# State-space layer with a mixture of experts: routing of a token tile in single steps between other work of VectorE, and the last tile's in eleven pieces

## The chip, the cores and the metric

The kernel runs on one core of one Trainium2 chip. A core has five engines, each with an instruction stream of its own: PE (TensorE, matrix products), DVE (VectorE), ACT (ScalarE), POOL (GpSimd, which here issues the indirect DMAs) and SP (SyncE, which issues the other DMAs). The metric is the time of one execution on the device in microseconds (us). It is the median of three runs.

## What is computed

4096 tokens of 256 values pass through one layer in two parts, each ended by a normalization. With `x` the tokens:

```python
xs, z = x @ W_in.T                       # 512 + 512 columns
xc = silu(causal_conv4(xs) + conv_b)
a  = softplus((xc @ W_x.T)[:, :32] @ W_dt.T + b_dt)
x1 = layernorm(2 * x + (xc * a * silu(z)) @ W_out.T)

s  = sigmoid(x1 @ gate_w.T)              # 16 experts in 4 groups
# keep the 2 groups whose best two (s + bias) sum highest, then the 4 best experts there
w  = 2.5 * s[chosen] / sum(s[chosen])
y  = sum over chosen e of w_e * ((silu(x1 @ Wg_e.T) * (x1 @ Wu_e.T)) @ Wd_e.T)
y  = y + (silu(x1 @ Ws_g.T) * (x1 @ Ws_u.T)) @ Ws_d.T      # shared expert
out = layernorm(2 * x1 + y)
```

## The kernel before

**Two stages.** The first runs over eight token tiles of 512 tokens (`t` is the tile, in four blocks of 128). For each tile PE makes the input products (`x_proj`, `z_proj`, line 678 and on), the product for dt (`dt_in`, `dt_out`), the output projection (`out_proj`, L739, or `out_proj_by_pairs`, L750, which takes the four chunks of the product `m` in two pairs as they come), the transposes of the normalized rows (`transposes`, L759), the gate's products (`gate`, L773) and the shared expert's (`shared_up` with lines 678 to 680, `shared_down`, L821). DVE makes the convolution's taps (L1359), the softplus in two halves (L1381, L1385), the norm (`norm_in` L1404 and L1409, `layer_norm` L1414 to L1421 with `inverse_root`, a chain of ten steps of 4 values per partition), the low parts of the weights (`weights_low`, L1397, twelve pieces), the shared activation (L1433), the residual (L1440), and the routing of the tile before: `gate_logits` (L1459), `route` (scores and group sums, L1466 to L1476), `pick` (the kept groups and the four best, L1483 to L1495), `choose` (the choice `sel`, with ties in order, L1500 to L1509, and the weights and slots, L1512 to L1523) and `place` (the row that each token gets with each expert, L1532 to L1545). `place` needs counts that PE makes from `sel` (`ranks`, L802, L805). A routing step works on 64 values per partition. Between two steps of which one needs the other stands a wait on a semaphore (`step`).

ACT normalizes (L1097), and makes the exponentials and logarithms. POOL makes the gate product `m` (L620, `gate_product`) and sends each token's row to the buffer of its experts (`send`, L628): 16 indirect DMAs per tile, for tile `t - 2` in tile `t`.

The second stage takes the sorted rows in 36 quads of four row tiles of 128. In each, PE turns the rows (`turn_x`, L933), multiplies by the expert's gate and up weights (`gate_up`, L949 to L951), turns the activation (`turn_act`, L959) and multiplies by the down weights (`down`, L973 to L975); ACT writes the results (L1243) and POOL sends them to `y_buf`, four indirect DMAs per quad (`send_results`, L670). Quads 0 to 11 are listed in a first table (`first_table`, made in tile 6 while its norm is under way), from the tokens of tiles 0 to 3; quads 12 to 35 in a second (`second_sizes`, `second_rows`, `table_out(1)`), which needs the counts of the last tile. Rows of an expert that no token fills get pad rows, from SP (`pads`, L459), before quad 12 is loaded (`load_tiles`, L532).

**What sets the order.** Each engine's stream is written out by hand, one `tile(t)` function per engine for tiles 1 to 6 and straight code for tile 7, in which the shared expert of tile 6 still runs and quad 0 begins. An engine runs its stream in order; `at_least(engine, name, n)` makes it wait until the semaphore has the value, and is left out where the engine is known to have waited for as much already. Four numbers say behind which quad the last tile's routing stands (`LATE_GATE, LATE_RANKS, LATE_SENDS, LATE_TABLE`): at the end of each quad DVE calls `late(q)`, behind `act_low`. `PADS_AT` gives the quad behind whose load each of the four groups' pads are issued. `PIECES_OF` says which weight pieces a tile makes.

## Time and profile before

| | |
|---|---|
| time, median of three runs (range) | 575.88 us (575.15 to 576.76) |
| the profiled execution | 575.87 us, of which its span is 574.1 us |
| granted clock of PE, mean over the span | 0.976 |
| busy share: PE, DVE, ACT, POOL | 91%, 76%, 65%, 58% |
| first stage, about | 0 to 307 us |
| quads, about | 307 to 541 us |

Times in the rows are microseconds from the start of the span. Each row of a timeline is an instruction, or several of one line in a row; in brackets stands how long the engine was idle before, and what released it. Matmuls overlap the next one's start, so a duration is not the time to the next row. "issue" means that the engine waited for nothing that the profile shows. DMAs issued by POOL appear there as DMA_INDIRECT rows of about a microsecond, the time that POOL takes to write the descriptors; the transfer runs behind.

### The profile page before, as it was taken

Reading aid. Unit: us, or ns where it says so; the run is one execution under the profiler, and the core shown is the slowest. Engines: PE = TensorE matmul, PEld = TensorE weight load, DVE = VectorE, ACT = ScalarE, POOL = GpSimd, SP = SyncE. Lnnn points to the kernel's source line nnn. Section 1 sums busy time; section 2 is a strip of 40 time slices with the busy share of each in tenths; the row PEclk is TensorE's granted clock in tenths of the full one; section 3 lists DMA queues with packets and bytes.
Section 4 is the critical chain, followed back from the end, with each engine's and each line's share of the span. In section 5 each row is a group of like instructions: output and inputs, shape, how many; then the busy total and the mean of one; then the engine's idle time right before and its main releaser. Section 6 shows DMA issues by size and latency. Waiting matters only on the chain.

```text
span 574.1 us, 11734 instructions
## 1 busy us (share of the span) xinstructions
PE 525.3 (91%) x3133; PEld 445.9 (78%) x3133; DVE 435.7 (76%) x1114; ACT 374.8 (65%) x962; POOL 333.0 (58%) x368
## 2 busy tenths in 40 slices
PE   5898899899999999999859898979999999999893
PEld 5687576677867778676658788979999999998782
DVE  4896799998999999999895577533544448897776
ACT  4694858668486683855723575756877777776643
POOL 3503102276575766856576667777777765766730
PEclk9999899999999999999989999998999999999897
DMA  7993303233142422313596657886666789995796
GB/s 180 311 280 122 120 38 118 78 135 131 66 152 79 155 100 92 131 50 115 186 389 228 227 158 219 272 260 197 208 218 196 221 318 306 317 300 173 270 397 236
DMA packets 70726, 111.21 MB, mean 194 GB/s; under 512 B 12708, under 2 KB 54053, under 8 KB 70152
## 3 DMA queue, kind: packets, MB, share of 16 engines
q1 hardware_dynamic: 53880, 71.37, 39.4%
q0 software_dynamic: 13056, 35.68, 16.7%
q10 hardware_dynamic: 3728, 3.42, 1.8%
q8 instruction: 29, 0.48, 0.4%
q14 instruction: 33, 0.27, 0.2%
HBM read 61.77 MB, written 50.74 MB: 196 GB/s over the span
## 4 chain that ended last, share of the span: by engine, by line
DVE 31%; PE 29%; issue 15%; DMA 11%; ACT 5%; POOL 5%; SPq 3%; ACTq 0%; POOLq 0%; DVEq 0%
DVE xc L1359 6%; DMA y_buf<-y_out,y_ids 4%; PE psum L739 4%; PE psum L949 3%; PE psum L951 3%; PE psum L950 3%; DVE sp L1381 3%; PE psum L933 3%; DMA y_in<-y_buf 2%; POOL x_buf L628 2%; DVE m L1385 2%; PE psum L959 2%; DMA tiles_in<-x_buf 2%; PE psum L678 2%; PE psum L679 2%
## 5 line engine op out<-in xcount | busy, mean ns | idle before, releaser
L628 POOL DMA_INDIRECT x_buf<-row,row_id x128 | 131.5, 1027 | 63.3 <-issue 35.9
L670 POOL DMA_INDIRECT y_buf<-y_out,y_ids x96 | 95.6, 996 | 44.4 <-issue 23.8
L620 POOL TENSOR_TENSOR m<-xc,zs 128x512 f32<-128x512 f32 x32 | 41.5, 1316 | 89.5 <-DVE shift L1421 43.2
L949 PE MATMUL psum<-ew_gu_hi,t_hi 128*128 x288 | 84.7, 294 | 0.0
L951 PE MATMUL psum<-ew_gu_hi,t_lo 128*128 x288 | 81.6, 283 | 0.0
L950 PE MATMUL psum<-ew_gu_lo,t_hi 128*128 x288 | 81.6, 283 | 0.0
L1359 DVE SCALAR_TENSOR_TENSOR xc<-psum,cw_taps,xc 128x511 f32<-128x511 f32 (+2 forms) x96 | 71.6, 747 | 7.8 <-ACT halo_x L1059 5.6
L1749 DVE TENSOR_TENSOR e_act<-g_act,psum 128x512 f32<-128x512 f32 x36 | 24.7, 686 | 45.3 <-ACT g_act L1228 42.9
L949 PEld LDWEIGHTS psum<-ew_gu_hi,t_hi 128*128 128x128 f32 x288 | 55.4, 193 | 0.2 <-issue 0.2
L950 PEld LDWEIGHTS psum<-ew_gu_lo,t_hi 128*128 128x128 f32 x288 | 55.4, 192 | 0.0
L678 PE MATMUL psum<-x_hi,win_hi 128*128 128x512 f32 x128 | 53.9, 421 | 1.5 <-issue 1.5
L951 PEld LDWEIGHTS psum<-ew_gu_hi,t_lo 128*128 128x128 f32 x288 | 55.2, 192 | 0.0
L739 PE MATMUL psum<-wout,m 128*128 128x256 f32 x224 | 50.2, 383 | 2.6 <-DVE m L1385 1.9
L680 PE MATMUL psum<-x_hi,win_lo 128*128 128x512 f32 x128 | 51.1, 399 | 0.0
L679 PE MATMUL psum<-x_lo,win_hi 128*128 128x512 f32 x128 | 50.9, 398 | 0.0
L1740 DVE TENSOR_TENSOR t_lo<-psum,t_hi 128x512 fp32r<-128x512 f32 x72 | 46.3, 683 | 6.0 <-ACT t_hi L1222 6.0
L739 PEld LDWEIGHTS psum<-wout,m 128*128 128x128 f32 x224 | 42.0, 190 | 10.7 <-DVE m L1385 5.3
L973 PE MATMUL psum<-ew_d_hi,a_hi 128*128 x144 | 44.4, 309 | 4.9 <-ACT tiles_in L1243 2.3
L1222 ACT ACTIVATE t_hi<-psum 128x512 fp32r<-128x512 f32 x72 | 39.2, 603 | 11.7 <-PE psum L933 11.5
L670 POOL DMA_INDIRECT y_buf<-y_in,y_ids x40 | 39.4, 986 | 12.2 <-issue 9.7
L1754 DVE TENSOR_TENSOR a_lo<-psum,a_hi 128x512 fp32r<-128x512 f32 x36 | 24.8, 690 | 28.0 <-ACT a_hi L1235 28.0
L1243 ACT ACTIVATE y_out<-psum,y_w 128x256 f32<-128x256 f32 x96 | 37.5, 478 | 11.6 <-DMA y_buf<-y_out,y_ids 7.9
(244 smaller groups left out, 1368.5 us busy)
## 6 DMA issues: line engine op xcount, KB each, us to landing
tiles_in<-x_buf SPq DMA_DIRECT2D x144, 144.0 KB
y_in<-y_buf SPq DMA_DIRECT2D x32, 512.0 KB, 6.3
xT<-in_x_T SPq DMA_DIRECT2D x8, 512.0 KB, 3.9
xtok<-in_x_tok SPq DMA_DIRECT2D x8, 512.0 KB
gu_hi_buf<-w_hi_now SPq DMA_DIRECT2D x8, 512.0 KB, 2.9
out_dram<-res ACTq DMA_DIRECT2D x6, 512.0 KB, 8.5
x_buf<-pad_row SPq DMA_DIRECT2D x17, 144.0 KB
raw_gu<-in_wg_T SPq DMA_DIRECT2D x16, 128.0 KB, 3.4
```

The lines of the kernel that those rows point to most:

```text
L628: nc.gpsimd.indirect_dma_start(out=x_buf, out_offset=bass.IndirectOffsetOnAxis(ap=row_id[t % ROWS][:, b, k:k + 1], axis=0), in_=row[t % RO ...
L670: nc.gpsimd.indirect_dma_start(out=y_buf, out_offset=bass.IndirectOffsetOnAxis(ap=y_ids[:, q % IDS, i:i + 1], axis=0), in_=y_sent[:, i, :] ...
L678: pe.matmul(o, w_hi, v_hi, start=start, stop=False)
L679: pe.matmul(o, w_hi, v_lo, start=False, stop=False)
L680: return pe.matmul(o, w_lo, v_hi, start=False, stop=stop)
L739: mm = pe.matmul(o, m[:, c, b * P:(b + 1) * P], wout[:, c, :], start=c == 0, stop=c == KI - 1)
L949: pe.matmul(o, t_hi[par][:, k, r], w_hi, start=k == 0, stop=False)
L950: pe.matmul(o, t_hi[par][:, k, r], w_lo, start=False, stop=False)
L951: mm = pe.matmul(o, t_lo[par][:, k, r], w_hi, start=False, stop=k == KD - 1)
L973: pe.matmul(o, a_hi[:, r], w_hi, start=True, stop=False)
L1359: V.scalar_tensor_tensor(xc[:, c, d:T], psum[:, x_bank(c), 0:T - d], taps[:, c, HALO - d:HALO - d + 1], xc[:, c, d:T], ALU.mult, ALU.add). ...
L1740: V.tensor_tensor(t_lo[par][:, k, :], x_turned(q, k), f32(t_hi[par][:, k, :]), ALU.subtract) \
```

## The change

In tiles 1 to 6 DVE no longer runs `route`, `pick` and `choose` of the tile before in one piece behind the norm. `route` is cut in seven functions, `pick` in seven, `choose` in twelve, `place` in four, and their steps stand one by one between the taps of the convolution, the halves of the norm and the steps of the inverse root. The wait that stood behind each step now stands ahead of the step that uses it (`mark` counts, `seen` waits). The weights and slots of a choice move to the start of the next tile, between the two halves of the residual; the weight pieces move behind the last convolution of the same tile. Tile 7 has the same steps in an order of its own, and the norm stands there as soon as its projection is there.

On PE, `out_proj_by_pairs` is used in all tiles, `x_proj(t + 1, 0)` stands ahead of `dt_out`, and the first half of `shared_down(t - 1)` (in tile 7 all of it) ahead of `transposes(t)`. ACT has the gate's exponential ahead of the second logarithm. The last tile's routing in quads 0 to 6 is cut in eleven pieces at two places of each quad, ahead of `act_low` (`late_first`) and behind it (`late_last`), with ranks and the second table's product a quad sooner; the pads are issued a quad sooner each. POOL's stream is the same.

```diff
-        LATE_GATE, LATE_RANKS, LATE_SENDS, LATE_TABLE = 0, 3, 3, 6
+        LATE_GATE, LATE_RANKS, LATE_SENDS, LATE_TABLE = 0, 2, 3, 5
         SETTLED = 5
-        PADS_AT = (9, 10, 11, 11)
+        PADS_AT = (8, 9, 10, 10)
         HALO_STEPS = 5
...
             def tile(t):
+                x_proj(t + 1, 0)
                 dt_out(t, range(0, 2))
                 if t > 1:
                     shared_down(t - 2, range(2, SUB))
-                    gate_turn(t - 1)
-                x_proj(t + 1, 0)
-                if t == 1:
-                    gate_turn(t - 1)
+                gate_turn(t - 1)
                 x_proj(t + 1, 1)
-                if t < WARM_TILES:
-                    z_proj(t + 1, 0)
+                z_proj(t + 1, 0)
                 dt_out(t, range(2, KI))
-                if t >= WARM_TILES:
-                    z_proj(t + 1, 0)
                 shared_up(t - 1, 0)
                 if t > 1:
                     ranks(t - 2, t)
                 x_proj(t + 1, 2)
-                out_proj(t)
+                out_proj_by_pairs(t)
                 z_proj(t + 1, 1)
                 x_proj(t + 1, 3)
                 shared_up(t - 1, 1)
                 z_proj(t + 1, 2)
                 z_proj(t + 1, 3)
+                shared_down(t - 1, range(0, 2))
                 transposes(t)
                 dt_in(t + 1)
-                shared_down(t - 1, range(0, 2))
                 gate(t)
 
             def spin(n, bank=SPARE_BANK):
...
             at_least(pe, "table_done", 2)
             turn_x(0, 0)
             shared_up(t - 1, 1)
+            shared_down(t - 1)
             transposes(t)
-            shared_down(t - 1)
             ranks(t - 1, t)
             gate_up(0, 0, tile_experts(0))
             gate(t)
...
                 log_part(t, range(0, 2))
                 conv_in(t + 1, range(0, 2))
                 abs_part(t, range(2, KI))
+                gate_exp(t - 1)
                 log_part(t, range(2, KI))
-                gate_exp(t - 1)
                 if t < 2:
                     weights_high(PIECES_OF[t][0])
...
+            def mark(ins, name):
+
+                counted[name] += 1
+                ins.then_inc(s[name], 1)
+
+            def seen(name, but=0):
+
+                dve.wait_ge(s[name], counted[name] - but)
+
+            def root_bits(v, half_bits, name):
+                seen(name)
+                mark(V.tensor_scalar(half_bits, v.bitcast(I32), 1, None, ALU.arith_shift_right), name)
...
+            def choose_ties(t):
+                seen("route_step")
+                mark(V.scalar_tensor_tensor(posn[:, :, :], posn[:, :, :], float(TOP), equal[:, :, :],
+                                            ALU.is_le, ALU.mult), "route_step")
...
             def tile(t, more=True):
-                softplus(t, 0)
-                if t > 1:
-                    residual(t - 2)
-                gate_logits(t - 1)
-                conv(t + 1, 0)
-                softplus(t, 1)
-                if t > 1:
-                    place(t - 2)
-                conv(t + 1, 1)
-                conv_halo(t + 1, 0)
+                n, r, p = t + 1, t - 1, t - 2
+                placed = p >= 0
+                if placed:
+                    weigh_chosen(p)
+                    slot_chosen(p)
+                    residual_half(p, 0)
+                    weight_sum(p)
+                    slots_to_rows(p)
+                    weight_guard(p)
+                    weight_norm(p)
+                    residual_half(p, 1)
+                    weights_to_rows(p)
+                    gate_logits(r)
+                softplus_sum(t, 0)
+                if not placed:
+                    gate_logits(r)
+                softplus_product(t, 0)
+                conv(n, 0)
+                softplus_sum(t, 1)
+                gate_one(r)
+                softplus_product(t, 1)
+                gate_score(r)
+                conv_tap(n, 1, 1)
+                if placed:
+                    place_rank(p)
+                gate_biased(r)
+                conv_tap(n, 1, 2)
+                if placed:
+                    place_rows(p)
+                group_pairs(r)
+                conv_tap(n, 1, 3)
+                if placed:
+                    place_top(p)
+                group_sums(r)
+                conv_halo(n, 0)
+                if placed:
+                    place_ids(p)
+                group_score(r)
                 if t < 2:
                     weights_low(PIECES_OF[t][0])
-                shared_act(t - 1, 0)
-                conv(t + 1, 2)
-                norm_in(t, range(0, 1))
+                shared_act(r, 0)
+                conv_tap(n, 2, 1)
+                group_compare(r)
+                conv_tap(n, 2, 2)
+                group_ties(r)
+                conv_tap(n, 2, 3)
+                group_better(r)
+                norm_sum(t, 0)
+                group_rank(r)
+                norm_stats(t, 0)
+                group_cap(r)
                 if t == TABLE_TILE:
                     first_table()
-                elif t > 2:
-                    for i in PIECES_OF[t - 1]:
-                        weights_low(i)
-                norm_in(t, range(1, 2))
-                layer_norm(t)
-                conv(t + 1, 3)
-                conv_halo(t + 1, 1)
+                norm_sum(t, 1)
+                pick_kept(r)
+                norm_stats(t, 1)
+                pick_top(r)
+                for b in range(SUB):
+                    norm_mean(t, b)
+                choose_compare(r)
+                norm_var(t)
+                choose_place(r)
+                root_bits(var[:, :], half_bits[:, :], "norm_step")
+                choose_above(r)
+                root_guess(rstd[:, :], half_bits[:, :], "norm_step")
+                choose_order(r)
+                root_z(var[:, :], **root)
+                choose_ties(r)
+                root_h(**root_of)
+                choose_sel(r)
+                root_once(**root_of)
+                root_h(**root_of)
+                root_series(root_z_[:, :], root_h_[:, :], "norm_step")
+                root_series_end(root_z_[:, :], root_h_[:, :], "norm_step")
+                root_last(**root)
+                norm_shift(t)
+                shared_act(r, 1)
+                conv(n, 3)
+                conv_halo(n, 1)
                 if t < 2:
                     weights_low(PIECES_OF[t][1])
-                shared_act(t - 1, 1)
-                route(t - 1)
-                pick(t - 1)
+                else:
+                    for i in PIECES_OF[t]:
+                        weights_low(i)
                 x1T_low(t)
                 if t < 2:
                     weights_low(PIECES_OF[t][2])
-                dt_low(t + 1)
                 if more:
                     x_low(t + 2)
-                choose(t - 1)
+                dt_low(n)
                 if t < 2:
                     weights_low(PIECES_OF[t][3])
 
...
+            def late_first(q):
+                if q == LATE_GATE + 1:
+                    group_compare(NT - 1)
+                    group_ties(NT - 1)
+                    group_better(NT - 1)
+                    group_rank(NT - 1)
+                    group_cap(NT - 1)
+                    pick_kept(NT - 1)
+                if q == LATE_GATE + 2:
+                    fill_rows(NT - 1)
+                if q == LATE_RANKS + 1:
+                    place(NT - 1)
+                if q == LATE_TABLE - 1:
+                    second_starts()
+                if q == LATE_TABLE:
+                    second_experts()
+                if q == LATE_TABLE + 1:
+                    table_out(1)
+
+            def late_last(q):
                 if q == LATE_GATE:
                     route(NT - 1)
                 if q == LATE_GATE + 1:
-                    pick(NT - 1)
-                if q == LATE_GATE + 2:
+                    pick_top(NT - 1)
                     choose(NT - 1)
-                if q == LATE_RANKS:
-                    place(NT - 1)
-                if q == LATE_TABLE - 2:
+                if q == LATE_RANKS + 1:
                     second_sizes()
                 if q == LATE_TABLE - 1:
                     second_rows()
-                if q == LATE_TABLE:
-                    table_out(1)
 
             def sums(q, part):
 
...
             t = NT - 1
             table_out(0)
-            residual(t - 2)
-            place(t - 2)
-            softplus(t, 0)
-            gate_logits(t - 1)
-            softplus(t, 1)
-            for i in PIECES_OF[TABLE_TILE - 1]:
-                weights_low(i)
-            route(t - 1)
-            shared_act(t - 1, 0)
-            pick(t - 1)
-            norm_in(t, range(0, 2))
-            layer_norm(t)
-            shared_act(t - 1, 1)
+            r, p = t - 1, t - 2
+            weigh_chosen(p)
+            slot_chosen(p)
+            residual_half(p, 0)
+            place_rank(p)
+            weight_sum(p)
+            place_rows(p)
+            slots_to_rows(p)
+            weight_guard(p)
+            place_top(p)
+            residual_half(p, 1)
+            weight_norm(p)
+            softplus_sum(t, 0)
+            weights_to_rows(p)
+            softplus_product(t, 0)
+            place_ids(p)
+            gate_logits(r)
+            softplus_sum(t, 1)
+            gate_one(r)
+            softplus_product(t, 1)
+            gate_score(r)
+            shared_act(r, 0)
+            gate_biased(r)
+            group_pairs(r)
+            group_sums(r)
+            group_score(r)
+            group_compare(r)
+            norm_sum(t, 0)
+            group_ties(r)
+            norm_stats(t, 0)
+            group_better(r)
+            norm_sum(t, 1)
+            group_rank(r)
+            norm_stats(t, 1)
+            group_cap(r)
+            for b in range(SUB):
+                norm_mean(t, b)
...
+            choose_order(r)
+            root_once(**root_of)
+            choose_ties(r)
+            root_h(**root_of)
+            choose_sel(r)
+            root_series(root_z_[:, :], root_h_[:, :], "norm_step")
+            weigh_chosen(r)
+            root_series_end(root_z_[:, :], root_h_[:, :], "norm_step")
+            slot_chosen(r)
+            root_last(**root)
+            weight_sum(r)
+            norm_shift(t)
             at_least(dve, "w_stored", 16 * PIECES)
             for k in range(KD):
                 turned_low(0, 0, k)
-            choose(t - 1)
+            weight_guard(r)
+            slots_to_rows(r)
+            weight_norm(r)
+            weights_to_rows(r)
             x1T_low(t)
-            place(t - 1)
-            residual(t - 1)
+            place(r)
+            residual(r)
```

The functions in the diff that are not shown hold one step each (`seen`, then `mark` around an instruction that stood in `route`, `pick`, `choose`, `place` or `inverse_root` before), as `choose_ties` does.

DVE, tile 4, the norm from its statistics (`BN_STATS`, `BN_AGGR`) into the inverse root, before:

```order
L1409 BN_STATS stats<-xtok 128x6 x2
L1414 BN_AGGR mv<-stats 128x2 x4
L1418 TENSOR_SCALAR var<-mv 128x4
L1338 TENSOR_SCALAR half_bits<-var 128x4
L1339 TENSOR_SCALAR rstd<-half_bits 128x4
L1340 SCALAR_TENSOR_TENSOR root_z<-var,rstd 128x4
L1341 TENSOR_TENSOR root_h<-root_z,rstd 128x4
L1342 SCALAR_TENSOR_TENSOR root_z<-root_h,root_z 128x4
L1344 SCALAR_TENSOR_TENSOR rstd<-root_h,rstd 128x4
```

Each of these rows but the statistics needs the one before it.

The same engine and place after, from the four best of the pick (`MAX top`) on:

```order
L1564 MAX top<-picked 128x8 x4
L1444 BN_AGGR mv<-stats 128x2 x4
L1578 TENSOR_TENSOR equal<-picked,top 128x64
L1579 TENSOR_TENSOR above<-picked,top 128x64
L1449 TENSOR_SCALAR var<-mv 128x4
L1583 SCALAR_TENSOR_TENSOR posn<-block_start,equal 128x64
L1324 TENSOR_SCALAR half_bits<-var 128x4
L1588 TENSOR_REDUCE nabove<-above 128x4
L1328 TENSOR_SCALAR rstd<-half_bits 128x4
L1592 TENSOR_TENSOR posn<-posn,nabove 128x64
L1332 SCALAR_TENSOR_TENSOR root_z<-var,rstd 128x4
L1597 SCALAR_TENSOR_TENSOR posn<-posn,equal 128x64
```

Between any two steps of the root stands now a step of the choice (`equal`, `above`, `posn`, `nabove`), which stood behind `x_lo` before.

PE, tile 7, from the end of the shared expert's gate and up products of tile 6 (`wsgu`) to the ranks, before:

```order
L680 MATMUL psum<-x1T_hi,wsgu_lo 128x512
L759 MATMUL psum<-ident,row1 128x128 x8
L821 MATMUL psum<-wsd,sh 128x256 x8
L802 MATMUL psum<-sel_5,tri 128x80
L805 MATMUL psum<-sel_5,ones 128x64
```

The transposes wait for ACT's normalized rows, and everything below them waits with them.

The same engine and place after:

```order
L678 MATMUL psum<-x1T_hi,wsgu_lo 128x512
L805 MATMUL psum<-wsd,sh 128x256 x8
L744 MATMUL psum<-ident,row1 128x128 x8
L786 MATMUL psum<-sel_5,tri 128x80
L789 MATMUL psum<-sel_5,ones 128x64
```

The eight products of the shared expert's second product (`wsd,sh`) moved from behind the transposes (`ident,row1`) to ahead of them.

## Rows read from the trace of the kernel before

**Rows 1.** Windows: start:end, length, busy us by engine, PE clock, DMA share, GB/s.

```profile
172.69:207.81 35.12, 34.75 (x155) 25.97 (x154) 33.26 (x92) 23.60 (x43) 23.61 (x27) 1.00 0.33 114
...
300.21:306.61 6.40, 6.40 (x30) 5.59 (x30) 3.69 (x14) 1.19 (x2) 4.88 (x6) 0.70 0.75 282
...
386.93:395.30 8.37, 8.37 (x49) 8.37 (x50) 2.07 (x3) 4.14 (x15) 6.24 (x8) 0.65 0.71 231
395.30:400.91 5.61, 5.61 (x50) 5.61 (x49) 2.58 (x4) 4.54 (x16) 4.39 (x5) 1.00 0.49 163
```

**Rows 2.** DVE timeline, tile 4: start, us, line, out<-in, count, [idle <-releaser].

```profile
178.72 1.22 DVE L1381 SCALAR_TENSOR_TENSOR sp<-psum,sp 128x1024 f32<-128x1024 f32 x1
...
189.00 1.21 DVE L1397 TENSOR_TENSOR ew_d_lo<-raw_d,w_hi_now 128x1024 fp32r<-128x1024 f32 x1
...
194.18 0.16 DVE L1421 SCALAR_TENSOR_TENSOR shift<-mv,rstd 128x4 f32<-128x4 f32 x1
...
197.51 0.18 DVE L1466 TENSOR_SCALAR sfc<-score 128x64 f32<-128x64 f32 x1
...
199.41 0.22 DVE L1483 TENSOR_TENSOR above<-gsc 128x64 f32<-128x64 f32 x1
199.55 0.22 DVE L1484 TENSOR_TENSOR posn<-gsc 128x64 f32<-128x64 f32 x1
199.80 0.22 DVE L1485 TENSOR_TENSOR posn<-posn,before 128x64 f32<-128x64 f32 x1
...
201.04 0.41 DVE L1495 MAX8 top<-picked 128x8 f32<-128x16 f32 x4
...
204.66 0.22 DVE L1500 TENSOR_TENSOR above<-picked,top 128x64 f32<-128x64 f32 x1
...
206.02 0.22 DVE L1509 TENSOR_TENSOR sel<-posn,above 128x64 bf16<-128x64 f32 x1
```

**Rows 3.** PE timeline, end of tile 4, same columns.

```profile
196.64 1.09 PE L759 MATMUL psum<-ident,row 128*128 128x128 f32 x8
...
201.00 1.89 PE L821 MATMUL psum<-wsd,sh 128*128 128x256 f32 x8
```

**Rows 4.** PE timeline, last token tile.

```profile
279.45 0.50 PE L678 MATMUL psum<-x1T_hi,wsgu_hi 128*128 128x512 f32 x1 [0.91 <-DVE res L1440]
...
287.00 3.72 PE L750 MATMUL psum<-wout,m 128*128 128x256 f32 x16 [0.19 <-DVE m L1385]
...
300.21 1.97 PE L759 MATMUL psum<-ident,row 128*128 128x128 f32 x8 [5.82 <-ACT row L1097]
301.97 4.65 PE L821 MATMUL psum<-wsd,sh 128*128 128x256 f32 x16
```

**Rows 5.** DVE timeline, norm of the last token tile.

```profile
292.65 0.69 DVE L1404 SCALAR_TENSOR_TENSOR xtok<-xtok,psum 128x512 f32<-128x512 f32 x1
...
297.89 0.16 DVE L1421 SCALAR_TENSOR_TENSOR shift<-mv,rstd 128x4 f32<-128x4 f32 x1
```

**Rows 6.** POOL timeline, sends of tokens (x_buf) and of results (y_buf).

```profile
285.77 2.05 POOL L628 DMA_INDIRECT x_buf<-row,row_id  x1 [0.16 <-issue]
...
327.37 0.96 POOL L628 DMA_INDIRECT x_buf<-row,row_id  x1 [0.30 <-issue]
332.15 1.00 POOL L670 DMA_INDIRECT y_buf<-y_out,y_ids  x1 [3.82 <-ACT y_out L1243]
334.67 1.01 POOL L670 DMA_INDIRECT y_buf<-y_out,y_ids  x1 [1.52 <-issue]
...
455.62 0.98 POOL L670 DMA_INDIRECT y_buf<-y_in,y_ids  x1 [0.30 <-issue]
```

**Rows 7.** PE timeline, three places in the quads.

```profile
356.52 0.66 PE L959 MATMUL psum<-ident,e_act 128*128 128x128 f32 x4 [2.61 <-DVE e_act L1749]
...
386.93 1.97 PE L933 MATMUL psum<-ident,tiles_in 128*128 128x128 f32 x8 [3.45 <-DMA tiles_in<-x_buf]
...
469.50 1.09 PE L933 MATMUL psum<-ident,tiles_in 128*128 128x128 f32 x8 [1.07 <-DMA tiles_in<-x_buf]
```

More of the change, by code:

```diff
@@ L1478, in pick, with gate_one, gate_score, gate_biased @@
-            def pick(t):
+            def gate_one(t):
+                dve.wait_ge(s["gate_exp"], t + 1)
+                mark(V.tensor_scalar(flat(sfc[:, :, :]), flat(score[:, :, :]), 1.0, None, ALU.add), "route_step")
+            def gate_score(t):
+                seen("route_step")
+                mark(V.reciprocal(flat(score[:, :, :]), flat(sfc[:, :, :])), "route_step")
+            def gate_biased(t):
+                seen("route_step")
+                mark(V.tensor_tensor(sfc[:, :, :], score[:, :, :],
+                                     gbias[:, :].unsqueeze(1).to_broadcast([P, SUB, E]), ALU.add), "route_step")
@@ L1483, in pick @@
-                step(V.tensor_tensor(ca, other, one, ALU.is_gt), t, False)
-                step(V.tensor_tensor(cb, other, one, ALU.is_equal), t)
-                step(V.tensor_tensor(cb, cb, before[:, :, :].unsqueeze(1).to_broadcast([P, SUB, NG, NG]), ALU.mult), t)
-                step(V.tensor_tensor(ca, ca, cb, ALU.add), t)
-                step(V.tensor_reduce(g1[:, :], ca.rearrange("p b g k -> p (b g) k"), axis=AX_X, op=ALU.add), t)
-                step(V.tensor_scalar(gcap[:, :], g1[:, :], GROUPS_KEPT - 0.5, -CAP_STEP, ALU.subtract, ALU.mult), t)
+                seen("route_step")
@@ new lines, in group_compare, with group_ties, group_better @@
+                mark(V.tensor_tensor(cmp_a, other, one, ALU.is_gt), "route_step")
+                mark(V.tensor_tensor(cmp_b, other, one, ALU.is_equal), "route_step")
+            def group_ties(t):
+                seen("route_step")
+                mark(V.tensor_tensor(cmp_b, cmp_b, before[:, :, :].unsqueeze(1).to_broadcast([P, SUB, NG, NG]),
+                                     ALU.mult), "route_step")
+            def group_better(t):
+                seen("route_step")
+                mark(V.tensor_tensor(cmp_a, cmp_a, cmp_b, ALU.add), "route_step")
@@ new lines, in pick_top, with pick, choose_compare @@
+                    mark(V.max(top8[:, b, :], picked[:, b, :]), "route_step")
+            def pick(t):
+                group_compare(t)
+                group_ties(t)
+                group_better(t)
+                group_rank(t)
+                group_cap(t)
+                pick_kept(t)
+                pick_top(t)
+            def choose_compare(t):
+                fourth = top8[:, :, TOP - 1:TOP].to_broadcast([P, SUB, E])
+                seen("route_step")
+                mark(V.tensor_tensor(equal[:, :, :], picked[:, :, :], fourth, ALU.is_equal), "route_step")
+                mark(V.tensor_tensor(above[:, :, :], picked[:, :, :], fourth, ALU.is_gt), "route_step")
@@ L1518, in choose, with weight_guard, weight_norm, weights_to_rows @@
+            def weight_guard(t):
+                seen("route_step")
+                mark(V.tensor_scalar(wsum[:, :], wsum[:, :], 1e-20, None, ALU.add), "route_step")
+            def weight_norm(t):
+                seen("route_step")
+                mark(V.reciprocal(nabove[:, :], wsum[:, :]), "route_step")
+            def weights_to_rows(t):
                 at_least(dve, f"sent{t % ROWS}", 16 * SUB * TOP * (t // ROWS))
-                step(V.scalar_tensor_tensor(row[t % ROWS][:, :, D:D + E], wsel[:, :, :], SCALE,
+                seen("route_step")
+                mark(V.scalar_tensor_tensor(row[t % ROWS][:, :, D:D + E], wsel[:, :, :], SCALE,
@@ L1639, in first_tile @@
                 V.tensor_tensor(wsgu_lo[:, :, :], wsgu_f, f32(wsgu_hi[:, :, :]), ALU.subtract).then_inc(s["wsgu_l"], 1)
-                norm_in(0, range(0, 2))
+                for h in range(2):
+                    norm_sum(0, h)
+                    norm_stats(0, h)
                 layer_norm(0)
@@ L1778, in norm @@
                 first, end = NORMS[k]
-                n, steps = end - first, NORM_STEPS * k
+                n = end - first
                 aggregate(k, range(first + aggregated, end))
                 at_least(dve, "o_agg", end)
-                V.tensor_scalar(o_var[:, 0:n], o_mv[:, 0:n, 1], EPS, None, ALU.add).then_inc(s["o_norm"], 1)
-                dve.wait_ge(s["o_norm"], steps + 1)
+                mark(V.tensor_scalar(o_var[:, 0:n], o_mv[:, 0:n, 1], EPS, None, ALU.add), "o_norm")
                 if k >= 2:
```

328 lines of the change are left out of this document (201 added, 127 removed).

## The prediction

> **What bounds the kernel now.** I read the windows first, then the timelines of DVE, PE and POOL at the places that the change touches. In the middle of the first stage PE is busy for 34.75 of the 35.12 us of a token tile, DVE for 33.26 [rows 1]. So a tile there is bound by PE, and a shorter chain on another engine can win at most the 0.37 us in between. It is otherwise at the entry to the experts. There PE waits 5.82 us for the normalized rows of the last tile, then runs its transposes in 1.97 us, where the same eight took 1.09 us in tile 4, and the shared expert's second product in 4.65 us [rows 3, 4]; the granted clock of that stretch is 0.70 [rows 1], so partly the lower of the two levels, 1.2 and 2.4 GHz, right behind the idle time. Behind that POOL decides. It waits 3.82 us for the first expert rows at 332.15, and from 334.67 to 455.62 it issues one indirect DMA each 1.27 us (95 steps), with 0.30 us between one and the next [rows 6]. PE's quads of 5.61 us are slower than POOL's four DMAs (5.1 us), but the 16 sends of the last token tile, which stand among POOL's work, put it some 20 us behind. Up to that point the end can move no further than the start of this POOL run moves.
>
> **The change, part by part.** The profiled execution took 575.87 us, 574.1 us of it its span; the median of the runs is 575.88, so the sums are made against either.
>
> 1. Routing inside the chain of tiles 2 to 6. DVE's segment from the second softplus to the norm's last step takes 194.34 - 178.72 = 15.62 us in tile 4 [rows 2]. The change takes the weight piece out (1.14 us to the next start) and puts in the score, pick and choice of the tile before: 201.45 - 197.51 = 3.94 for the first two and 206.24 - 204.66 = 1.58 for the third, 5.5 together. With every step at its old cost the segment would be 15.62 - 1.14 + 5.5 = 20.0. But these small steps wait for one another. A neighbour that does not depend on the step before starts 0.14 us after it (199.41 to 199.55), one that does 0.25 us (199.55 to 199.80) [rows 2]; interleaved with the norm's steps or between the long taps, each of some 34 steps drops about 0.11 us, 3.7 us in all: 16.3. That is 0.7 more than before, and PE gets eight matmuls of the shared expert, 1.89 us [rows 3], ahead of its transposes to run meanwhile. So PE does not wait until the segment passes 15.62 + 1.89 = 17.5 us. What is left of PE's 0.37 us of idle, with small waits on the residual, goes: about -0.4 a tile in tiles 2 to 5, -1.65 together. In tile 6 the first table's ten dependent steps stand in this chain, as they did before, where the other tiles have their weight piece: at 0.25 each 2.5 us. Before, PE waited there for 2.5 - 1.14 = 1.4; now for 16.3 + 2.5 - 17.5 = 1.3. They have no short neighbours, and the routing around them overlaps worse, so I take +0.5 (0 to +1.3). Sum -1.15.
>
> 2. The entry. PE loses its 0.91 us wait for the residual [rows 4], and about 0.9 of the shared product has slid into tile 6's wait: it reaches the last output projection 1.8 sooner. That ends at 287.00 + 3.72 = 290.72, but DVE takes the norm up only at 292.65, since the pick stands ahead of it; from there to the norm's end it is 297.89 + 0.16 - 292.65 = 5.40 [rows 5], and behind ACT's normalization the transposes start at 300.21 [rows 4]. In the changed kernel the norm follows the projection at once, but the second half of the shared activation stands in it and needs PE's second gate product, so of the 1.9 lost only little comes back: I take the transposes 1.8 sooner, not 3. PE now has the shared product to do while it waits, so 4.65 leave the path behind the transposes, and with a short idle time in place of 5.82 the transposes take 1.09 or a little less, not 1.97: -0.95. That is -1.8 - 4.65 - 0.95 = -7.4 on PE's path. If the wait stayed as long as 3 us and the clock fell all the same, it would be -6.4.
>
> A page adds this on its own. The Trainium skill (TensorE: Matmul & The Clock Gate) has the engine start slow and be released by activity; the row of the 1.97 us transposes agrees, and no number here rests on it.
>
> 3. What POOL makes of it. PE's path gives -1.15 - 7.4 = -8.55 for the first expert rows. POOL still has its own 32 sends of tiles 5 and 6, which begin at 285.77 behind the last gate product and end at 327.37 + 0.96 [rows 6]. They move with the tiles and with the sooner start of tile 7, -1.15 - 1.8 = -2.95; then the 3.82 us wait shrinks to one gap of 0.30, -3.5, and the 1.52 us between the first DMA and the second, when others were not yet ready, to 0.30, -1.2. That is -7.65, later than PE's path, so this is the term that counts. If the 1.52 stays, it is -6.45.
>
> 4. The last tile's routing in quads 0 to 6. The same steps in smaller pieces. Before, PE waits 2.61 us for DVE at 356.52 [rows 7], behind the table's long piece; that wait goes. The new table product stands one quad sooner, right behind the second-table steps it needs, and there PE waits an estimated 2 to 2.8 us, since DVE has some ten dependent steps at 0.25 in that quad. Net about 0 on PE, and off the path while POOL is behind: 0.
>
> 5. Pads sooner. Before quad 12 PE waits 3.45 us for its tiles [rows 7], and the quad after it runs 8.37 us at a clock of 0.65 where the next takes 5.61 [rows 1]: 3.45 + 2.76 = 6.2 us. With the pads of the last groups issued ahead of the load of quad 11 and the second table a quad sooner, this wait should be nearly gone. But POOL runs without a gap through it, and PE only comes to its later results (quads 22 to 26) sooner, where it waits for the buffers that POOL must empty. Before, such a wait stands at 469.50 with 1.07 us [rows 7]. I count 0; the bound is -6.2 if POOL were no limit, and +1.5 if the new wait, some 7 us long, lowers the clock as the one before quad 12 did.
>
> Sum: -1.15 - 1.8 - 3.5 - 1.2 = -7.65, and 575.9 - 7.65 = **568.2 us**.
>
> **The rivals.** (A) This forecast.
>
> (B) The slower side: the small steps do not overlap. DVE's steps then cost 0.25 each wherever they stand, the segment is 20.0 us, and PE waits 20.0 - 17.5 = 2.5 us in each of tiles 2 to 6, 12.5, while the 1.65 of step 1 is lost: 568.2 + 12.5 + 1.65 = 582. It shows from 17.5 us; the change as a whole loses from about 17.5 + 7.65/5 = 19. For it: DVE is busy for 33.26 of 35.12, and all of the work is still there, now in the chain that PE waits for. Against it: the 0.14 against 0.25 us in [rows 2].
>
> The Trainium skill (VectorE: DVE Perf Modes, The DRAIN you can't avoid and Rules for kernel authors) says that the semaphore between two operations costs nothing, since the pipe drains in either case, and that one should lower the number of operations rather than of semaphores; by it the interleaving would win nothing and B would be the likeliest. The rows differ for steps as small as these, so it keeps a small chance.
>
> (C) POOL is no limit: quad 12's 6.2 us stay won, 568.2 - 6.2 = 562. For it: PE is the busier engine, and 5.61 per quad is above 5.1. Against it: 95 DMAs in a row with 0.30 between [rows 6].
>
> (D) The entry gains on PE, but POOL's sends of tiles 5 and 6 do not start sooner, as their gate product waits for DVE's first softplus product of tile 7, ahead of which thirteen steps and the residual now stand. Then only the 3.5 us wait closes: 575.9 - 3.5 = 572.4; with +1.5 from a clock that falls in the later waits, 574.
>
> **How the numbers follow.** A 0.50, C 0.10, D 0.20, B 0.17, and 0.03 for a wait somewhere that I have not seen. About 0.3%, 1.7 us, can be told from no change. A and C are faster, and half of D: 0.70; the other half of D and a little of B's lower end are the same: 0.12; slower 0.18. The range reaches from just below C, 561.5, to past D, 577, where the unknown waits of steps 4 and 5 would put it, and leaves out B.
>
> **What would show it.** Step 1: DVE's segment in tile 4 at 16 to 17 us and the tile's period at 34.6 to 35; B if PE waits over 2 us ahead of the transposes. Step 2: the shared product ahead of the last transposes, these at about 1 us. Step 3: the first expert DMA at about 326, with no gap behind the sends; D if it is at 329. Step 5: no wait at quad 12, but new waits of PE on POOL's DMAs around quads 22 to 26, 6 to 8 us together; C if there are none. Wrong altogether if the second table or the pads come later than the quads that need them.

## The result and the profile after

| | before | changed |
|---|---|---|
| median (range) | 574.87 us (573.81 to 576.76) | 565.65 us (564.04 to 566.67) |
| runs | 8 | 8 |
| profiled execution: span | 574.1 us | 563.7 us |
| granted clock, mean | 0.976 | 0.981 |

The ratio is 0.9833, with a 95% interval of 0.9814 to 0.9852: faster by 1.7%, 9 to 10 us, where 7.65 were forecast. The two profiled executions lie 10.4 us apart, 1.2 more than the medians; a difference of this size between two traces is not told apart here from that between two executions.

The windows of the changed kernel, from one dt product (the last work of a tile's chain on PE) to the next, for tiles 4, 5 and 6, and from there to the end of the entry (the turn of quad 2's rows); the columns are those of [rows 1]:

```profile
161.08:195.59 34.51, 34.51 (x156) 26.16 (x155) 30.73 (x93) 23.84 (x43) 24.38 (x27) 1.00 0.33 114
195.59:230.05 34.46, 34.46 (x155) 26.14 (x154) 30.80 (x93) 23.85 (x43) 24.33 (x27) 1.00 0.33 116
230.05:266.53 36.48, 34.71 (x156) 26.08 (x154) 32.14 (x102) 23.19 (x43) 24.81 (x28) 1.00 0.23 79
266.53:305.75 39.22, 34.99 (x184) 26.30 (x182) 27.03 (x101) 19.73 (x36) 28.61 (x29) 1.00 0.80 279
```

The same stretches of the kernel before:

```profile
162.45:197.57 35.12, 34.75 (x155) 25.94 (x154) 33.26 (x93) 23.59 (x44) 23.61 (x27) 1.00 0.33 113
...
232.69:268.67 35.98, 34.84 (x155) 25.96 (x154) 33.78 (x101) 22.75 (x43) 22.50 (x27) 1.00 0.23 81
268.67:314.57 45.90, 38.57 (x192) 29.31 (x190) 36.28 (x129) 19.99 (x36) 31.15 (x31) 0.93 0.75 267
```

A tile in mid-stage takes 34.5 us instead of 35.1, and PE is busy all through it; DVE is busy for 30.7 us, not 33.3, with the same steps. The entry takes 39.2 us, not 45.9. Of the difference at its end, 314.57 - 305.75 = 8.8 us, the tiles hold 2.1 and the entry 6.7.

DVE's timeline in tile 4 of the changed kernel, from the second softplus sum to the norm's last step, which answers to [rows 2]:

```profile
176.38 1.22 DVE L1402 SCALAR_TENSOR_TENSOR sp<-psum,sp 128x1024 f32<-128x1024 f32 x1 [1.00 <-ACT sp L1070]
...
189.59 0.18 DVE L1449 TENSOR_SCALAR var<-mv 128x4 f32<-128x4 f32 x1
189.68 0.28 DVE L1583 TENSOR_TENSOR_SCAN posn<-block_start,equal 128x64 f32<-128x64 f32 x1
189.88 0.14 DVE L1324 TENSOR_SCALAR half_bits<-var 128x4 int32<-128x4 int32 x1
189.93 0.20 DVE L1588 TENSOR_REDUCE nabove<-above 128x4 f32<-128x64 f32 x1
190.06 0.16 DVE L1328 TENSOR_SCALAR rstd<-half_bits 128x4 int32<-128x4 int32 x1
...
191.54 0.16 DVE L1349 TENSOR_TENSOR root_z<-root_z,root_h 128x4 f32<-128x4 f32 x1
191.73 0.16 DVE L1353 SCALAR_TENSOR_TENSOR rstd<-root_z,rstd 128x4 f32<-128x4 f32 x1
191.93 0.16 DVE L1453 SCALAR_TENSOR_TENSOR shift<-mv,rstd 128x4 f32<-128x4 f32 x1
```

From 189.59 to 190.06 five steps start, 0.12 us apart on average; the last steps of the root, with nothing woven in, stand 0.20 apart (191.54 to 191.73). The segment is 192.09 - 176.38 = 15.71 us, about as long as the 15.62 before, with the steps in it that took 5.5 us in the routing of before, and without the weight piece (1.14 us).

PE's timeline, at the end of tile 4, at the end of tile 6, in the entry and in the quads, which answers to [rows 3, 4, 7]:

```profile
192.99 1.89 PE L805 MATMUL psum<-wsd,sh 128*128 128x256 f32 x8
194.71 1.04 PE L744 MATMUL psum<-ident,row 128*128 128x128 f32 x8
...
263.82 1.99 PE L805 MATMUL psum<-wsd,sh 128*128 128x256 f32 x8 [1.77 <-DVE sh L1472]
...
276.19 0.50 PE L676 MATMUL psum<-x1T_hi,wsgu_hi 128*128 128x512 f32 x1 [1.14 <-DVE res L1478]
...
291.77 3.72 PE L805 MATMUL psum<-wsd,sh 128*128 128x256 f32 x16 [1.41 <-DVE sh L1472]
296.70 1.09 PE L744 MATMUL psum<-ident,row 128*128 128x128 f32 x8 [1.21 <-ACT row L1077]
...
347.20 0.33 PE L815 MATMUL psum<-ident,tile_ef 128*1 128x96 f32 x2 [2.42 <-DVE tile_row L1766]
...
370.22 1.09 PE L913 MATMUL psum<-ident,tiles_in 128*128 128x128 f32 x8 [1.15 <-DMA tiles_in<-x_buf]
...
457.60 1.97 PE L913 MATMUL psum<-ident,tiles_in 128*128 128x128 f32 x8 [2.95 <-DMA tiles_in<-x_buf]
```

The wait of 5.82 us ahead of the last transposes became 1.41 and 1.21, and the product that stood behind them, 4.65 us, runs in between in 3.72. The wait of 3.45 us ahead of quad 12 is gone; 1.15 us stand ahead of quad 11 (370.22), whose tiles SP now loads behind the last eight pads (issued from 358.80, the tiles from 364.49). In its place stands the wait of 2.95 us ahead of quad 26 (457.60), with a granted clock of 0.65 behind it, to 465.96.

POOL's timeline: the first send of tile 5, the last of tile 6, the first two result sends and the last of quad 19, which answers to [rows 6]:

```profile
281.35 2.05 POOL L626 DMA_INDIRECT x_buf<-row,row_id  x1 [0.16 <-issue]
...
321.65 0.96 POOL L626 DMA_INDIRECT x_buf<-row,row_id  x1 [0.30 <-issue]
323.26 1.00 POOL L668 DMA_INDIRECT y_buf<-y_out,y_ids  x1 [0.65 <-issue]
325.78 1.01 POOL L668 DMA_INDIRECT y_buf<-y_out,y_ids  x1 [1.52 <-issue]
...
446.66 0.98 POOL L668 DMA_INDIRECT y_buf<-y_in,y_ids  x1 [0.30 <-issue]
```

The first result send comes at 323.26, 8.89 us sooner; quad 19's last, 8.96 sooner. What PE won at quad 12 did not move POOL's run.

### The profile page after: what moved, and what is told of

It is laid out like the page before. It is cut to its first block, busy times and chain, and to the rows that moved or that the text cites. A ratio compares the mean times of both kernels' runs of the same rounds, so it can differ in the third digit from the quotient of the medians.

```text
span 563.7 us, 11698 instructions
## 1 busy us (share of the span) xinstructions
PE 521.9 (93%) x3133; PEld 445.6 (79%) x3133; DVE 415.1 (74%) x1114; ACT 375.8 (67%) x962; POOL 337.1 (60%) x368
## 4 chain that ended last, share of the span: by engine, by line
PE 60%; DVE 13%; DMA 10%; ACT 7%; issue 5%; SPq 3%; POOL 1%; ACTq 0%; DVEq 0%; POOLq 0%
PE psum L735 6%; PE psum L676 6%; PE psum L677 6%; PE psum L678 5%; PE psum L929 4%; PE psum L710 4%; PE psum L931 4%; PE psum L930 4%; PE psum L913 4%; PE psum L805 3%; DMA y_in<-y_buf 3%; DMA gu_hi_buf<-w_hi_now 2%; PE psum L953 2%; PE psum L955 2%; PE psum L954 2%
## 5 line engine op out<-in xcount | busy, mean ns | idle before, releaser
L626 POOL DMA_INDIRECT x_buf<-row,row_id x128 | 135.5, 1059 | 65.5 <-issue 36.5
L735 PE MATMUL psum<-wout,m 128*128 128x256 f32 x256 | 57.3, 382 | 0.0
L735 PEld LDWEIGHTS psum<-wout,m 128*128 128x128 f32 x256 | 48.0, 190 | 8.8 <-DVE sp L1402 2.6
```

The costliest lines, as they stand in the source:

```text
L626: nc.gpsimd.indirect_dma_start(out=x_buf, out_offset=bass.IndirectOffsetOnAxis(ap=row_id[t % ROWS][:, b, k:k + 1], axis=0), in_=row[t % RO ...
L735: mm = pe.matmul(o, m[:, c, b * P:(b + 1) * P], wout[:, c, :], start=c == 0 and b % 2 == 0, stop=c == KI - 1 and b % 2 == 1)
```

## The experiments

Times are medians; the ratio to the kernel before in the same series stands behind each, with its interval. The changed kernel's is 0.9833.

**The first stage alone.** The changed kernel with the last tile's routing and the pads as before:

```diff
-        LATE_GATE, LATE_RANKS, LATE_SENDS, LATE_TABLE = 0, 2, 3, 5
+        LATE_GATE, LATE_RANKS, LATE_SENDS, LATE_TABLE = 0, 3, 3, 6
-        PADS_AT = (8, 9, 10, 10)
+        PADS_AT = (9, 10, 11, 11)
```

(`late_last` then holds the steps of the old `late`, and `late_first` none.)

> The changed kernel with the last tile's routing, the second table and the pads put back to where they were before (three long pieces, ranks behind quad 3, table product in quad 6, pads a quad later). Theory: what counts is when POOL's run of result sends starts, since SP waits for the results of the first 20 quads ahead of the tiles of quad 26; the first result send stays at about 323, so the wait ahead of quad 12 comes back (PE idle 3 to 4 us and a lower clock behind it) but the wait at quad 26 shrinks by as much: 565 to 567 us. Rival: the wait ahead of quad 12 is a gain of its own, and without it the kernel takes 570 to 571 us.

567.06 us, ratio 0.9851 (0.9809 to 0.9894). PE's timeline ahead of quads 12 and 26:

```profile
380.27 1.97 PE L913 MATMUL psum<-ident,tiles_in 128*128 128x128 f32 x8 [3.35 <-DMA tiles_in<-x_buf]
...
462.86 1.09 PE L913 MATMUL psum<-ident,tiles_in 128*128 128x128 f32 x8 [1.17 <-DMA tiles_in<-x_buf]
```

The wait at quad 12 is back and the one at quad 26 has shrunk to about what it was before (1.07); the time is 1.4 us above the changed kernel's, 1.0 by the ratios, and the intervals overlap.

**The late routing and pads alone**, in the kernel before:

> The kernel before with only the other part of the change: the last tile's routing in eleven pieces a quad sooner, and the pads a quad sooner; the first stage as it was. Theory: PE loses its wait of 3.45 us ahead of quad 12 and its slow quad, some 5 us, and waits as much longer for the tiles of quad 26, as POOL's run still starts at 332 to 335: 574 to 576 us, no change. Rival: the 5 us stay, 569 to 571 us.

575.02 us, ratio 1.0004 (0.9982 to 1.0025): nothing. The wait at quad 26 has grown to

```profile
465.94 1.97 PE L933 MATMUL psum<-ident,tiles_in 128*128 128x128 f32 x8 [3.96 <-DMA tiles_in<-x_buf]
```

So all the gain that can be measured comes from the first stage and the entry.

**The wait behind each step.** Every computing instruction of the changed kernel where it is, and a wait right behind each step:

```diff
-            def mark(ins, name):
+            def mark(ins, name, more=False):
                 counted[name] += 1
                 ins.then_inc(s[name], 1)
+                if not more:
+                    dve.wait_ge(s[name], counted[name])
```

(`more` is set where the kernel before had no wait behind the step either. The wait ahead of the user stays, and finds its count reached.)

> The changed kernel, every instruction where it is, but with the wait of each routing and root step right behind the step, as in the kernel before, not ahead of the step that uses it. Theory: each of some 34 steps in DVE's segment of a tile then costs about 0.25 us instead of 0.13, the segment from the second softplus to the norm's last step goes from 15.7 to 19 us or more, PE waits 1.5 to 2.5 us in each of tiles 2 to 6 and in the entry: 573 to 579 us. Rival: the wait costs nothing, since the engine empties between two instructions in any case: 565 to 567 us.

592.99 us, ratio 1.0295 (1.0249 to 1.0341), slower than expected of either. DVE's timeline in tile 4:

```profile
191.33 1.22 DVE L1404 SCALAR_TENSOR_TENSOR sp<-psum,sp 128x1024 f32<-128x1024 f32 x1 [1.00 <-ACT sp L1070]
...
206.70 0.29 DVE L1585 TENSOR_TENSOR_SCAN posn<-block_start,equal 128x64 f32<-128x64 f32 x1
206.91 0.14 DVE L1326 TENSOR_SCALAR half_bits<-var 128x4 int32<-128x4 int32 x1
207.08 0.22 DVE L1590 TENSOR_REDUCE nabove<-above 128x4 f32<-128x64 f32 x1
207.34 0.17 DVE L1330 TENSOR_SCALAR rstd<-half_bits 128x4 int32<-128x4 int32 x1
...
209.47 0.16 DVE L1351 TENSOR_TENSOR root_z<-root_z,root_h 128x4 f32<-128x4 f32 x1
209.74 0.16 DVE L1355 SCALAR_TENSOR_TENSOR rstd<-root_z,rstd 128x4 f32<-128x4 f32 x1
210.00 0.16 DVE L1455 SCALAR_TENSOR_TENSOR shift<-mv,rstd 128x4 f32<-128x4 f32 x1
```

and PE's at the end of tiles 3 and 4:

```profile
171.92 3.62 PE L805 MATMUL psum<-wsd,sh 128*128 128x256 f32 x8 [2.78 <-DVE sh L1474]
...
210.85 1.99 PE L805 MATMUL psum<-wsd,sh 128*128 128x256 f32 x8 [2.75 <-DVE sh L1474]
```

The same steps stand 0.21 us apart where they stood 0.12 apart, and the segment is 210.16 - 191.33 = 18.83 us, 0.2 short of the theory's 19. Not all of the 3.1 us more is the waits' place. In the woven part a step takes 0.20 to 0.26 us, as the same steps do behind one wait in the kernel before. But in the last steps of the root two waits for the same count now stand in a row, and a step takes 0.27 us (209.47 to 209.74), where it takes 0.20 in the changed kernel and in the kernel before, each with one wait; over five steps that is 0.35 us. So the place of the waits is worth some 2.8 us of the segment, and most of the 27 us, not all.

The time was priced too low: PE waits 2.75 us, and where the granted clock falls (0.54 from 171.92 to 175.50) the product takes 3.62 us for 1.89. It waits for the shared activation (`sh`), which stands behind the norm on DVE, not for the transposes' rows.

The Trainium skill's sentence that the semaphore costs nothing extra (VectorE: DVE Perf Modes, The DRAIN you can't avoid), measured there on eight copies, does not hold for steps as small as these, with 0.21 us for 0.12. The same section, pointing to Two Vector instructions with no wait between them, says that an operation that is not held starts earlier. The 0.12 us, less than the 0.14 to 0.28 that the steps themselves take, agree with that.

**The shared product behind the last transposes:**

```diff
-            shared_down(t - 1)
             transposes(t)
+            shared_down(t - 1)
```

> The changed kernel with one pair of lines of the entry put back: PE makes the shared expert's second product of tile 6 behind the last transposes, not ahead of them. Theory: the product's 3.7 us return to the path behind the transposes, PE idles some 5 to 6 us ahead of them, and at the lower clock the transposes take about 2 us and the product 4.6: first result send 4 to 5.5 us later and 569 to 571 us in all. Rival: POOL's own sends, which end at 321.7 and are followed by the first result send within 0.65 us, cover most of it: 565 to 567 us.

570.73 us, ratio 0.9919 (0.9892 to 0.9945), as the theory had it, though the first result send comes 6.4 us later and not 4 to 5.5. PE's last transposes and POOL's first result send:

```profile
298.21 1.97 PE L744 MATMUL psum<-ident,row 128*128 128x128 f32 x8 [6.34 <-ACT row L1077]
```

```profile
329.68 1.00 POOL L668 DMA_INDIRECT y_buf<-y_out,y_ids  x1 [3.98 <-ACT y_out L1223]
```

Two lines of PE's order are worth 5 us: the idle time is 6.34 us, near the 5.82 of before, the granted clock falls (0.50 from 298.21 to 300.20), and POOL waits 3.98 us, near the 3.82 of before.

**SP's wait later.** SP waits for the results of the first 20 quads ahead of the tiles of quad 26. If this wait alone holds PE up, putting it two quads later frees it:

```diff
-        LAG = 4
+        LAG = 6
```

> The changed kernel with one number changed: SP waits for the results of the first 20 quads, and reads the first of them back, two quads later (LAG 6 in place of 4), so that the tiles of quads 26 and 27 are loaded ahead of this wait. Theory: what PE won ahead of quad 12 was given back by this wait alone (2.95 us of idle ahead of quad 26 and 2.7 us at the lower clock behind it), so most of it stays won: 560 to 562 us. Rival: the engine that is behind is POOL, whose sends hold PE up elsewhere by the same amount, or the queues, 95% busy there: 565 to 567 us.

564.49 us, ratio 0.9864 (0.9809 to 0.9918): 0.5 us below the rival's range, 2.5 above the theory's, and not told apart from the changed kernel. The wait has only moved, to PE's down product, which waits for ACT to write the result before it; ACT itself waits 3.81 us there, until 455.39, for POOL's DMAs to empty the buffer:

```profile
457.21 0.38 PE L953 MATMUL psum<-ew_d_hi,a_hi 128*128 x1 [2.51 <-ACT y_out L1223]
```

> The kernel before with the last tile's routing and pads of the changed kernel, as in the run of that name, and SP's wait for the first 20 quads' results two quads later. Theory: the late routing alone was worth nothing only since this wait took it back; with the wait two quads later, its 4 to 5 us show: 570 to 572 us. Rival: POOL's backlog takes it back at another place: 574 to 576 us.

575.0 us, ratio 1.001 (0.9979 to 1.004): the rival again.

> The kernel before with only SP's wait two quads later. Theory: PE is held up by this wait for 1.07 us there, and comes to it late, since it waited ahead of quad 12: 574 to 575 us, no change that can be told. Rival: the later wait is a gain of its own, whatever the routing does: 570 to 572 us.

574.13 us, ratio 0.9991 (0.9963 to 1.0019), no change. So the theory that this one wait takes the late routing's gain back fell: with it out of the way, a result buffer that POOL has not yet emptied does the same.

**The table product later as well**, in the changed kernel with SP's wait later, behind the gate and up products of quad 6:

```diff
-                if q == LATE_TABLE:
-                    table_mm(1)
                 if q + 1 < NQ:
                     gate_up(j, u + 1, experts)
+                if q == LATE_TABLE:
+                    table_mm(1)
```

> The changed kernel with SP's wait two quads later, and PE's product of the second table behind the gate and up products of quad 6, not ahead of them, so that PE does not wait 2.42 us for DVE's last steps of the table. Theory: with that wait out of the way PE's own path counts, and 2 us more are won: 558 to 560 us. Rival: the second table comes 3 us later to SP, and the tiles of quad 12 with it, so the wait ahead of quad 12 takes it back: 560 to 562 us.

567.71 us, ratio 0.9883 (0.9843 to 0.9922), above what either expected: the 2.42 us wait went, and 2.79 us came ahead of quad 11, where 1.15 had stood. No gain.

**Four result sends more.** If POOL's run is what holds PE up, work added to it comes through in full:

```diff
-                for i in range(SUB):
+                for n in range(SUB * (2 if q == 4 else 1)):
+                    i = n % SUB
                     nc.gpsimd.indirect_dma_start(
-                        out=y_buf, ...
+                        out=y_buf if n < SUB else twin_buf, ...
```

(and the counts that wait for this buffer raised by as much.)

> The changed kernel, in which POOL sends the four results of quad 4 a second time, into a buffer that nothing reads: four indirect DMAs more, 5.2 us, in its run of sends. Theory: this run without gaps holds PE up in quads 24 to 26, so what is added to it comes through in full: 570 to 571.5 us, and PE's idle time there grows by 5 us. Rival: POOL has slack, and PE's own path or the DMA queues set the time: 565 to 567 us.

570.07 us, ratio 0.9919 (0.9888 to 0.995): 0.86 points above the changed kernel's, 4.9 us of the 5.2 added, with an uncertainty of some 2. PE's timeline:

```profile
380.28 0.58 PE L956 MATMUL psum<-ew_d_hi,a_hi 128*128 x1 [3.50 <-ACT y_out L1226]
...
463.06 1.97 PE L916 MATMUL psum<-ident,tiles_in 128*128 128x128 f32 x8 [3.29 <-DMA tiles_in<-x_buf]
```

The time came as expected, its place did not: the wait ahead of quad 26 is 3.29 us, not much above 2.95, and the new 3.50 us stand ahead of quad 9's down product. There ACT waits 4.81 us, until 378.47, for the second sends out of quad 4's buffer. What POOL sends later, PE gets later, by whichever buffer comes first.

> The kernel before with the same four sends more. Theory: POOL's run held PE up there already, though only for 1.07 us as PE came late; 4 to 5 us come through: 578 to 580 us. Rival: PE's wait ahead of quad 12 was the limit, and POOL had slack before: 575 to 576 us.

581.09 us, ratio 1.0126 (1.0075 to 1.0176): 7 us more, and above the expectation. PE's wait ahead of quad 26 has grown from 1.07 us:

```profile
472.20 1.97 PE L936 MATMUL psum<-ident,tiles_in 128*128 128x128 f32 x8 [2.77 <-DMA tiles_in<-x_buf]
```

The granted clock behind it is now 0.50 (472.20 to 477.00), and the quad takes 9.15 us instead of 5.67, so that PE is 6.2 us behind from there (481.35 for 475.17), more than the 5.2 added. So POOL's run set the time in the kernel before too.

**The tiles' product behind**, in tiles 1 to 6:

```diff
-                shared_down(t - 1, range(0, 2))
                 transposes(t)
                 dt_in(t + 1)
+                shared_down(t - 1, range(0, 2))
```

> The changed kernel, in which PE makes the first half of the shared expert's second product behind the next tile's dt product in tiles 1 to 6, as before, and not ahead of the transposes. Theory: PE then comes to the transposes when ACT has just begun to normalize, and waits about 1.2 us in each of tiles 2 to 5 and more in tile 6, which the product had covered: the tile's period goes from 34.5 to 35.5 us or more, 570 to 573 us in all. Rival: the interleaving of DVE alone keeps the period, as the product is done somewhere in any case: 565 to 567 us.

570.87 us, ratio 0.9946 (0.9914 to 0.9978). PE's timeline, tiles 4 and 5:

```profile
195.57 1.10 PE L744 MATMUL psum<-ident,row 128*128 128x128 f32 x8 [0.86 <-ACT row L1077]
196.50 3.60 PE L710 MATMUL psum<-xc,wx 128*96 128x512 f32 x8
...
231.84 3.60 PE L710 MATMUL psum<-xc,wx 128*96 128x512 f32 x8
```

A tile takes 231.84 - 196.50 = 35.34 us, no less than before, and in tile 6 PE waits 2.98 us for the normalized rows, where the kernel before waits 0.76. So the routing inside the norm's chain wins nothing without the product ahead of the transposes as cover.

## Why the prediction was right, and where it was not

The forecast, 568.2 us, was 2.5 us above the measured 565.65, inside the range; the direction and the place were right, several terms were not, and some of their errors cancel.

**Step 1, the tiles.** The segment was forecast at 16.3 us and took 15.71. The gain in tiles 2 to 5 was mis-sized: 1.65 forecast; the dt product of tile 6 starts at 230.05 and not 232.68, and in tile 2 at 90.67 and not 90.39, so 2.9 measured. The forecast took the 0.37 us of PE's idle time as the bound. But the period fell by 0.61. PE's busy time fell too, from 34.75 to 34.51. The first matmul behind the wait for the residual has 0.50 us in its row [rows 4] and the next ones 0.39, so some 0.1 us of that wait hides in a busy row; the rest of the 0.24 is not traced.

Tile 6 was right in number, 0.5 forecast and 36.48 - 35.98 = 0.5 measured, but that is luck. The wait ahead of its transposes in the kernel before was reckoned at 1.4 us and is 0.76:

```profile
267.74 1.09 PE L759 MATMUL psum<-ident,row 128*128 128x128 f32 x8 [0.76 <-ACT row L1097]
```

The changed kernel's 1.77 us (263.82) is a wait of the shared product for its activation, not of the transposes for their rows.

The cover of 1.89 us, from which the 17.5 us of rival B came, was wrong. The product waits for the shared activation, which DVE makes behind the norm's last step. With a segment of 15.71 us it starts at 192.99, some 0.3 us behind the activation's end (192.70), so PE waits from about 16.0 us on; by this the run with the waits behind each step should wait 18.83 - 16.0 = 2.8, and it has 2.75 in its row. Rival B's 582 us were therefore too few: that run took 593, with a segment shorter than B's 20.0. That B did not come true was argued rightly from the 0.14 against 0.25 us in [rows 2], and the same run shows it.

**Step 2, the entry.** -7.4 forecast, -6.7 measured. The transposes came 3.5 us sooner in all (2.1 of it from the tiles, so 1.4 for the 1.8 forecast), and took 1.09 us; 4.65 us left the path. The wait of 0.91 us for the residual, which was to go, is 1.14 (276.19). That the shared activation would hold up the norm was right, as DVE waits for it in the middle of the norm:

```profile
291.03 0.69 DVE L1472 TENSOR_TENSOR sh<-sg,psum 128x512 f32<-128x512 f32 x1 [2.33 <-ACT sg L1098]
```

On PE's path the sum was close, -8.55 forecast and -8.8 measured, as two errors cancel: the tiles gave 1.0 more and the entry 0.7 less.

**Step 3, POOL.** The first result send was forecast at about 326, -6.45, and the run behind it at -7.65; both came at -8.89. The sends of tile 5 start 4.42 us sooner, not 2.95, as DVE's first softplus product of tile 7 does (277.38 for 281.81). A gap was overlooked; in the kernel before POOL stood still between the sends of tiles 5 and 6, until DVE had the rows of tile 6:

```profile
308.40 0.96 POOL L628 DMA_INDIRECT x_buf<-row,row_id  x1 [1.60 <-DVE row_id L1545]
```

It shrank to 0.30 (-1.3). The 3.82 us wait became 0.65 (-3.17, forecast -3.5). The 1.52 us between the first and the second result send, which the forecast closed to 0.30 as "others were not yet ready", did not change at all. So -4.42 - 1.3 - 3.17 = -8.89: 2.8 us that the forecast did not have, against 1.5 that did not come.

**Steps 4 and 5.** The new wait at the table product is 2.42 us (2 to 2.8 forecast). The wait ahead of quad 12 is gone, and what it gave is given back: a lead of 13.78 us that PE has from quad 13 on (395.30 to 381.52) is 9.2 us behind quad 26 (475.17 to 465.96). The zero of this step was right and shown: the late part alone is worth nothing, and four sends more on POOL come through. The forecast put the waits at the buffers that POOL must empty; in the changed kernel it is SP's wait for POOL's sends that comes first (quad 19's last send is issued at 446.66, quad 26's loads at 450.65), and with that later, the buffers. Rival C, by which quad 12's 6.2 us are kept, did not come true. Nor did D: that softplus product, which D had start no sooner, came 4.43 us sooner.

**What stays open.** The last 0.3 to 1.5 us between POOL's -8.9 and the whole: it lies in the quads behind 26, and the traces differ by as much between executions. That a version with fewer sends on POOL would be faster was not tried; only the other way, more sends. Nor was PE's new order tried with the routing left in one piece behind the norm. Taken back in the tiles, that order costs 6.5 us, and at the entry 5, so how much of the gain it would bring alone is not known.

## What to carry to other kernels

Small dependent steps of VectorE cost about half as much here (0.12 us for 0.20 to 0.25) when two chains are woven into each other and each wait stands ahead of its user. What a wait right behind each step costs in time depends on whether another engine waits for the chain; here PE waited 2.75 us for it. Before a freed wait is counted as a gain, look for the engine that runs without a gap through it: here POOL, 20 us behind, took back what PE won at quad 12, and a run that adds to its work measures this directly. Read what a matmul waits for before it is used as cover: a product that itself waits for the end of a chain covers little of it.

## What was not expected

Waits right behind the steps, with no computing instruction added or moved, cost 27 us (565.65 to 592.99): 3.1 us of DVE's chain in a tile, and on top of it the lower clock behind PE's waits of some 2.8 us, in some tiles (3.62 us for a product of 1.89, granted clock 0.54 from 171.92 to 175.50) and not in others (1.99 us, 1.00 from 210.85 to 212.80). The 1.52 us between POOL's first and second result send were the same in both kernels, to the hundredth.
